# Grouped attention: the norm as four stages of the attention's pipeline instead of a block ahead of it

### What is the reference?

```
h = h + L1_attn(layernorm(h))      # 64 samples, T = 113, D = 256, float32
def L1_attn(x):                    # 16 heads of 64, 4 key/value heads
    q = rope(x @ Wq); k = rope(x @ Wk); v = x @ Wv
    att = softmax(causal(q @ k.T / 8))
    return (att @ v) @ Wo
def layernorm(h): return (h - mean(h)) / sqrt(var(h) + 1e-5)
```

### Which lines change?

The norm block is gone. Its work is done a sample at a time by stages at the head of the attention's pipeline: statistics on VectorE (lag 0), the root on GpSimd (lag 1), scaling on ScalarE (lag 1), transposes on TensorE into the PSUM bank ptr that the turned weights use too, and their copy to SBUF on ScalarE (lag 2). All attention stages move seven steps back (BASE). xnt is a ring of 16 samples (four quads), read at fixed places; the copy of the current sample (xcur) is gone. The loops are unrolled 16 times instead of 8. The weights' loads are issued by ScalarE's queue, the stores four steps later than the residual.

```diff
-        m = Memory(nc, ctx, "g_")
-        xnt = m.sb("xnt", [P, KD, SAMPLES * T])
-        with ExitStack() as inner:
-            n = Memory(nc, inner, "gn_")
-            pt = [n.ps(f"pt{b}", [P, KD, 512]) for b in (0, 1)]
-            norm = Norm(n, xnt, pt)
-            block = inner.enter_context(nc.Block())
-
-            @block.sync
-            def _(sp):
-                norm.sync(sp, h_in)
-
-            @block.gpsimd
-            def _(pool):
-                norm.gpsimd(pool)
-
-            @block.scalar
-            def _(act):
-                norm.scalar(act)
-
-            @block.tensor
-            def _(pe):
-                norm.tensor(pe, idf)
-
-            @block.vector
-            def _(dve):
-                norm.vector(dve)
-
-        with ExitStack() as inner:
-            grouped_attention(nc, Memory(nc, inner, "ga_"), inner, io, idf, xnt, h_in, h_out)
-
-
-def grouped_attention(nc, m, ctx, io, idf, xnt, h_in, h_out):
-    N, LEAD, UNROLL = SAMPLES, 16, 8
+        grouped_attention(nc, Memory(nc, ctx, "ga_"), ctx, io, idf, h_in, h_out)
+
+
+def grouped_attention(nc, m, ctx, io, idf, h_in, h_out):
+    N, LEAD, UNROLL, TILES = SAMPLES, 16, 16, 8
...
-    xcur = [m.sb(f"xcur{b}", [P, KD, T]) for b in (0, 1)]
+    xnt = m.sb("xnt", [P, KD, UNROLL * T])
+    nh = [m.sb(f"nh{b}", [P, D]) for b in range(TILES)]
+    xn = [m.sb(f"xn{b}", [P, D]) for b in range(4)]
+    stats = m.sb("stats", [P, 6])
+    mv = [m.sb(f"mv{b}", [P, 2]) for b in range(4)]
+    consts = m.sb("consts", [P, 3])
+    spare = m.sb("spare", [1, 1])
+    rstd = [m.sb(f"rstd{b}", [P, 1]) for b in range(4)]
+    back = [m.sb(f"back{b}", [P, 1]) for b in range(4)]
...
+    STATS, ROOT, SCALE, XT, BASE = 0, 1, 1, 2, 7
     CORE, EXP, TURN, OUT, END = 5, 6, 7, 8, 9
+    XT_TO_TURN = BASE + TURN - XT
     block = ctx.enter_context(nc.Block())
     scored = psc[0:T, :, 0:C].rearrange("p g (r t) -> p g r t", r=REP)
 
+    def rounds(s, t):
+
+        return 32 * (s // TILES) if isinstance(s, int) else (s - t % TILES) * 4
...
+        def load_norm(s, t):
+            wait(sp, a_xn, s - (TILES - 1))
+            copy_rows(sp, nh[t % TILES], h_in[bass.ds(s, 1), :, :].rearrange("s t d -> (s t) d"), nloaded[t % TILES])
 
         def load(s, t):
-            wait(sp, stored[t], 32 * (s // UNROLL) if isinstance(s, int) else (s - t) * 4)
-            copy_rows(sp, h[t], h_in[bass.ds(s, 1), :, :].rearrange("s t d -> (s t) d"), loaded[t])
+            wait(sp, stored[t % TILES], rounds(s, t))
+            copy_rows(sp, h[t % TILES], h_in[bass.ds(s, 1), :, :].rearrange("s t d -> (s t) d"), loaded[t % TILES])
 
         def store(s, t):
             sp.wait_ge(d_h, s + 1)
-            copy_rows(sp, h_out[bass.ds(s, 1), :, :].rearrange("s t d -> (s t) d"), h[t], stored[t])
-
-        in_steps(sp, [(END, store), (CORE, load)], N, LEAD, UNROLL)
-        for t in range(UNROLL):
-            sp.wait_ge(stored[t], 32 * (N // UNROLL))
+            copy_rows(sp, h_out[bass.ds(s, 1), :, :].rearrange("s t d -> (s t) d"), h[t % TILES], stored[t % TILES])
+
+        in_steps(sp, [(BASE + END + 4, store), (0, load_norm), (BASE + CORE, load)], N, 2 * LEAD, UNROLL)
...
+        def root(s, t):
+            b = t % 4
+            pool.wait_ge(d_st, s * 2 + 2)
+            wait(pool, a_xn, s - 3)
+            pool.tensor_tensor(back[b][0:T, :], mv[b][0:T, 0:1], consts[0:T, 2:3], ALU.mult).then_inc(g_rstd, 1)
+            pool.tensor_tensor(rstd[b][0:T, :], mv[b][0:T, 1:2], consts[0:T, 0:1], ALU.add).then_inc(g_rstd, 1)
+            pool.wait_ge(g_rstd, s * 4 + 2)
+            pool.tensor_tensor(rstd[b][0:T, :], rstd[b][0:T, :], consts[0:T, 1:2], ALU.pow).then_inc(g_rstd, 1)
+            pool.wait_ge(g_rstd, s * 4 + 3)
+            pool.tensor_tensor(back[b][0:T, :], back[b][0:T, :], rstd[b][0:T, :], ALU.mult).then_inc(g_rstd, 1)
...
-        def current(s, t):
-            wait(pool, t_v, s - 1)
-            pool.tensor_copy(xcur[t % 2][:], xnt[:, :, bass.ds(s * T, T)]).then_inc(g_x, 1)
-
...
-        in_steps(pool, [(1, rotate_keys), (1, rotate_queries), (EXP, normal), (CORE, current)], N, LEAD, UNROLL)
+        in_steps(pool, [(BASE + 1, rotate_keys), (BASE + 1, rotate_queries), (BASE + EXP, normal),
+                        (ROOT, root)], N, LEAD, UNROLL)
...
+        for tile, name in ((wq[:].rearrange("p k r a c -> p k (r a c)"), "gwq"),
+                           (wk[:].rearrange("p k a c -> p k (a c)"), "gwk"), (wv[:], "gwv")):
+            act.dma_start(tile, io[name].rearrange("(k p) n -> p k n", p=P)).then_inc(weights, 16)
...
+        def scaled(s, t):
+            act.wait_ge(g_rstd, s * 4 + 4)
+            wait(act, t_xt, s - 3)
+            act.activation(xn[t % 4][0:T, :], nh[t % TILES][0:T, :], ACT.Identity, scale=rstd[t % 4][0:T, 0:1],
+                           bias=back[t % 4][0:T, 0:1]).then_inc(a_xn, 1)
+
+        def normal_turned(s, t):
+            act.wait_ge(t_xt, s + 1)
+            wait(act, t_v, s - (BASE + EXP))
+            act.activation(xnt[:, :, t * T:(t + 1) * T], ptr[:, 0:KD * T].rearrange("p (k t) -> p k t", k=KD), ACT.Copy)\
+                .then_inc(a_xt, 1)
...
-        in_steps(act, [(TURN, turned(0)), (EXP, weigh(0)), (TURN, turned(1)), (EXP, weigh(1)),
-                       (TURN, turned(2)), (TURN, outs(0)), (TURN, turned(3)), (EXP, values), (TURN, outs(1))],
+        in_steps(act, [(BASE + TURN, turned(0)), (BASE + EXP, weigh(0)), (BASE + TURN, turned(1)), (XT, normal_turned),
+                       (BASE + EXP, weigh(1)), (BASE + TURN, turned(2)), (BASE + TURN, outs(0)),
+                       (BASE + TURN, turned(3)), (BASE + EXP, values), (BASE + TURN, outs(1)), (SCALE, scaled)],
                  N, LEAD, UNROLL)
...
-        dve.wait_ge(weights, 144)
+        def normalise(s, t):
+            dve.wait_ge(nloaded[t % TILES], rounds(s, t) + 32)
+            wait(dve, g_rstd, s * 4 - 12)
+            wait(dve, d_st, s * 2)
+            dve.bn_stats(stats[0:T, :], nh[t % TILES][0:T, :]).then_inc(d_st, 1)
+            dve.wait_ge(d_st, s * 2 + 1)
+            dve.memset(spare[:], 0.0)
+            dve.bn_aggr(mv[t % 4][0:T, :], stats[0:T, :]).then_inc(d_st, 1)
...
-        in_steps(dve, [(END, residual), (0, rope_keys), (EXP, inverse), (0, rope_queries), (CORE, shift)],
-                 N, LEAD, UNROLL)
+        in_steps(dve, [(BASE + END, residual), (BASE, rope_keys), (BASE + EXP, inverse), (BASE, rope_queries),
+                       (BASE + CORE, shift), (STATS, normalise)], N, LEAD, UNROLL)
...
-        pe.wait_ge(weights, 144)
-        pe.wait_ge(g_made, 4)
+        pe.wait_ge(g_made, 7)
+
+        def turn_normal(s, t):
+            pe.wait_ge(a_xn, s + 1)
+            wait(pe, a_xt, s)
+            wait(pe, a_tr, (s - XT_TO_TURN) * 4 + 2)
+            for k in range(KD):
+                ins = pe.transpose(ptr[:, k * T:(k + 1) * T], xn[t % 4][0:T, k * P:(k + 1) * P], idf[0:T, 0:T])
+            ins.then_inc(t_xt, 1)
...
+            if isinstance(p, int) and p == 0:
+                pe.wait_ge(weights, 144)
+            pe.wait_ge(a_xt, p + QUAD)
             bank_free(p)
             wait(pe, d_qm, p)
-            project(wk, bass.ds(p * T, C)).then_inc(t_k, 1)
+            project(wk, slice(t * T, t * T + C)).then_inc(t_k, 1)
...
-            project(wq[:, :, r, :, :], bass.ds((p - r) * T, C)).then_inc(t_q, 1)
+            project(wq[:, :, r, :, :], slice((t - r) * T, (t - r) * T + C)).then_inc(t_q, 1)
 
         def project_values(s, t):
-            pe.wait_ge(g_x, s + 1)
             pe.wait_ge(d_qm, turned_by(s + EXP))
             wait(pe, a_v, s)
             for k in range(KD):
-                ins = pe.matmul(px[0:T, 0, 0:KV * DH], xcur[t % 2][:, k, :], wv[:, k, :], start=(k == 0), stop=(k == KD - 1))
+                ins = pe.matmul(px[0:T, 0, 0:KV * DH], xnt[:, k, t * T:(t + 1) * T], wv[:, k, :], start=(k == 0), stop=(k == KD - 1))
...
+                if g == 2:
+                    pe.wait_ge(a_xt, min(s + XT_TO_TURN + 1, N) if isinstance(s, int) else s + (XT_TO_TURN + 1))
...
-        in_steps(pe, [(0, project_keys), (TURN, turn_weights(0)), (CORE, scores(0)), (TURN, turn_weights(1)),
-                      (0, project_queries), (TURN, weighted(0)), (TURN, turn_weights(2)), (CORE, scores(1)),
-                      (TURN, turn_weights(3)), (OUT, output), (EXP, project_values), (TURN, weighted(1))],
-                 N, LEAD, UNROLL)
+        in_steps(pe, [(BASE, project_keys), (BASE + TURN, turn_weights(0)), (BASE + CORE, scores(0)),
+                      (BASE + TURN, turn_weights(1)), (BASE, project_queries), (XT, turn_normal),
+                      (BASE + TURN, weighted(0)), (BASE + TURN, turn_weights(2)), (BASE + CORE, scores(1)),
+                      (BASE + TURN, turn_weights(3)), (BASE + OUT, output), (BASE + EXP, project_values),
+                      (BASE + TURN, weighted(1))], N, LEAD, UNROLL)
```

(70 more changed lines are left out.)

### What does the profiler show before the change?

How to read it: one execution, slowest core, us unless ns; L and a number is a source line. 1 busy time by engine, 2 the same in 40 slices (tenths; PEclk the granted TensorE clock), 3 DMA queues, 4 the chain that set the end, 5 groups by cost and what they waited for, 6 DMA issues and landing times. The chain is left out here.

```text
span 4794.5 us, 58689 instructions
## 1 busy us (share of the span) xinstructions
PE 3755.7 (78%) x17802; PEld 2266.7 (47%) x17802; DVE 3095.7 (65%) x4007; ACT 1871.5 (39%) x3595; POOL 2357.9 (49%) x1729
## 2 busy tenths in 40 slices
PE   5788778777788878765887765999999986099891
PEld 2334333333333333334766653666666655066560
DVE  2998898989989899996566654666666645000112
ACT  4556555555555555541233331333333331021120
POOL 4676676667666677663222223444444421650325
PEclk7889898888889888897688886999999995599995
DMA  2000000000000000002111121000000015362655
GB/s 65 13 21 22 21 18 11 21 21 13 21 21 21 21 18 15 8 8 73 35 31 30 30 60 54 15 16 16 17 17 17 17 33 178 120 205 83 184 155 140
DMA packets 164609, 225.82 MB, mean 47 GB/s; under 512 B 15472, under 2 KB 143152, under 8 KB 164112
## 3 DMA queue, kind: packets, MB, share of 16 engines
q1 hardware_dynamic: 146288, 170.01, 11.6%
q0 software_dynamic: 14592, 40.98, 3.3%
q10 hardware_dynamic: 3488, 11.97, 0.6%
HBM read 144.92 MB, written 77.99 MB: 46 GB/s over the span
## 5 line engine op out<-in xcount | busy, mean ns | idle before, releaser
L324 POOL TENSOR_TENSOR m_dbu<-m_du,m_bs 128x904 f32<-128x904 f32 x512 | 1072.3, 2103 | 478.2 <-DVE m_hs L520 478.0
L520 DVE TENSOR_TENSOR_SCAN m_hs<-m_da,m_dbu 128x904 f32<-128x904 f32 x512 | 1042.2, 2036 | 62.5 <-ACT m_da L455 37.8
L639 PE MATMUL m_py<-m_hs,idf 128*128 128x452 f32 x2048 | 1007.5, 620 | 1.2 <-DVE m_hs L529 1.2
L455 ACT ACTIVATE m_da<-m_delta,m_nega 128x448 f32<-128x448 f32 x1024 | 605.8, 628 | 319.0 <-DVE m_hs L520 308.0
L529 DVE TENSOR_TENSOR m_hs<-m_hs,m_pc 128x904 f32<-128x904 f32 x512 | 560.8, 1095 | 54.4 <-PE m_pc L630 39.2
L639 PEld LDWEIGHTS m_py<-m_hs,idf 128*128 128x128 f32 x2048 | 443.7, 217 | 273.4 <-issue 254.6
L630 PE MATMUL m_pc<-m_bc,m_sel 96*128 96x452 bf16 x512 | 203.3, 397 | 372.8 <-DVE m_hs L529 372.6
L1402 POOL TENSOR_TENSOR ga_pr<-ga_pr,ga_rec 113x1808 f32<-113x1808 f32 x64 | 205.5, 3211 | 558.8 <-DVE ga_rec L1477 558.8
L2008 DVE COPY ex_ans<-ex_pd 128x512 f32<-128x512 f32 x32 | 22.1, 691 | 560.1 <-PE ex_pd L2061 560.1
L1473 DVE TENSOR_REDUCE ga_tot<-ga_pr 113x16 f32<-113x1808 f32 x64 | 130.3, 2036 | 295.4 <-ACT ga_pr L1418 295.4
L630 PEld LDWEIGHTS m_pc<-m_bc,m_sel 96*128 96x128 bf16 x512 | 50.4, 98 | 559.1 <-DVE m_hs L529 540.5
(11 more groups left out here) (258 smaller groups left out, 6670.2 us busy)
## 6 DMA issues: line engine op xcount, KB each, us to landing
ex_wi<-in_ewi SPq DMA_DIRECT2D x16, 1024.0 KB, 5.0
ex_wo<-in_ewo SPq DMA_DIRECT2D x16, 1024.0 KB, 8.2
m_patches<-in_patches SPq DMA_DIRECT2D x16, 768.0 KB, 5.9
places<-en_zero ACTq DMA_DIRECT2D x16, 512.0 KB, 3.2
ex_tok<-places SPq DMA_DIRECT2D x16, 512.0 KB, 9.0
answers<-ex_ans SPq DMA_DIRECT2D x16, 512.0 KB, 9.7
ex_x<-normal POOLq DMA_DIRECT2D x16, 452.0 KB, 4.3
h<-m_fresh SPq DMA_DIRECT2D x16, 448.0 KB
```

What stands on the lines that cost most here:

```text
L324: pool.tensor_tensor(dbu[i % 4][:], du[b][:, 2 * jp:2 * jp + 2].rearrange("p j s t -> p j (s t)"), bs[:, n, :].unsqueeze(1).to_broadcast([ ...
L455: ins = act.activation(da[i % 2][:, j * C:(j + 1) * C].rearrange("p (s t) -> p s t", s=QUAD)[:, :, 1:T], delta[b][:, 2 * jp + j, :, 1:T], ...
L520: dve.tensor_tensor_scan(cell[:].rearrange("p j c -> p (j c)"), da[i % 2][:, 0:2 * C], dbu[i % 4][:].rearrange("p j c -> p (j c)"), 0.0, A ...
L639: ins = pe.matmul(py[:, j, 0:C], idf[:, :], hs[i % 4][:, j, :], start=(n == 0), stop=(n == NS - 1))
```

### How long did it take before?

| what | value |
| --- | --- |
| median of 3 runs | 4793.02 us (4791.06 to 4800.13) |
| the profiled execution's own time | 4796.2 us |
| its span, mean granted clock | 4794.5 us, 0.87 |
| PE / DVE / ACT / POOL busy, whole span | 78% / 65% / 39% / 49% |
| norm block, window 2848 to 2910 us | PE 27.96, DVE 50.94, ACT 15.77, POOL 20.08 us busy; clock 0.51; DMA share 0.44 |
| weights of attention, 2910 to 2930 us | PE 6.26, DVE 1.30 us busy; clock 0.54; DMA share 0.61 |
| eight samples of attention, 3356 to 3472 us | PE 116.00, DVE 69.41, ACT 40.97, POOL 45.75 us busy; clock 1.00; DMA share 0.06 |
| the mixer, the first 17 of 40 slices of the span | PE 5 to 8 tenths busy, clock 7 to 9 tenths |

### What happened to the run time?

Slower: a run takes 4.7% more time than it did.

| what | before | after |
| --- | --- | --- |
| median | 4792.04 us (4 runs) | 5018.02 us (4 runs, 5014.77 to 5020.93) |
| ratio to before | | 1.0468, 95% interval 1.045 to 1.0486 |
| profiled span | 4794.5 us | 5013.1 us |
| mean granted clock | 0.87 | 0.855 |

The change costs 226 us, 4.7%. It was forecast slower, but at 4933 us, and 5018 lies above the whole range of 4850 to 4985.

What follows compares the result with a forecast made beforehand. The prediction took TensorE, busy throughout at full clock, as the limit where the change acts. Its sum was 4793 - 55 (start) + 175 (longer steps) + 20 (clock) = about 4933 us, range 4850 to 4985.

Steps and rivals of the forecast that it cites:

- The start: Between the norm block's first load and the first key projection: 72 us become 15 to 18, saving about 55 us.
- The chain and its lack of slack: ScalarE's second half of exponentials starts 3.3 us later; sum, rotation and output product follow; TensorE waits 3.0 us a step.
- The rival: VectorE's hidden slack absorbs the exponentials' delay; only 19 us of transposes stand against 55: about 4757 us; chance of faster 0.12.
- The step that failed: the clock: TensorE idling some 3 us of 18 lowers its granted clock slightly, as in the mixer: perhaps 15 to 25 us added.
- The forecast's 175: In the 53 steps where both stages run, each grows about 3.3 us, transposes included: 175 us.
- The forecast's 14.5 us for a step: TensorE at full clock is busy for all 116 us of a stretch of eight samples, 14.5 us each.
- The two added transposes: Two more TensorE transposes a sample, from four taking 0.65 us: 0.33 us each sample.

### Why the direction was right and the size wrong

**The main cause.** The change put the copy of the turned norm ahead of the second half of the exponentials on ScalarE, and that copy can only run once TensorE has finished the step's query projection. The exponentials, the sum, the query rotation and so the output product come about 3 us later in every step in which both stages run. With those two stages swapped back and all else of the change kept, the kernel took 4743 us instead of 5018; with the delay of the exponentials alone added to the old kernel, it took 4983 instead of 4792. The norm's work in the pipeline is not the cause. The late output product costs twice: TensorE waits for it 140.5 us in the whole kernel (0.9 before), and the product then runs at a lower clock, busy 350.5 us instead of 236.5.

**The start: right.** Some 55 us were to be saved ahead of the first key projection, which was to begin 15 to 18 us after the first load instead of 72. Measured: 16.1 us instead of 71.8.

**The chain and its lack of slack: right, its size somewhat high.** The forecast was that the second half of the exponentials starts 3.3 us later relative to before, that nothing absorbs this, and that TensorE waits 3.0 us in each of 53 steps, 159 us. Measured: begun 3.70 us after the projection's start instead of 0.64, so 3.06 later, and a wait of 2.72 us; 140.5 us of idle time before the output product in the whole kernel. The rival, that slack in VectorE's chain absorbs the delay and the kernel takes 4757 us, did not come true; its time is close to what the kernel takes when the order is mended, 4743, as that sum too has the saved start and no delay.

The Trainium skill, page "Perfetto Trace Analysis", section "Tensor Engine Instruction (MATMUL, LD_WEIGHTS)", states that ScalarE and VectorE execute strictly first in, first out. By that statement a stage that waits holds all behind it; this trace agrees: ScalarE was idle for 2.70 us up to the copy's start at 3615.01, while the input of the exponentials behind it was there by 3609.96, when their first half, which needs the same input, began.

**The step that failed: the clock.** The prediction gave "a small drop" of the clock 15 to 25 us in all, by analogy with the mixer, where TensorE is 5 to 8 tenths busy at a granted clock of 0.7 to 0.9. It did not price what the clock does to the work right behind the wait. TensorE idles here in one piece each step, and the 3.7 us product behind it then took 5.2 to 6.7 us. The granted clock over one of 6.72 us was 0.53, near the lower level of 1.2 GHz, and over one of 5.24 us 0.69, so at the lower level for a part of it. Over the kernel the same products were busy 350.5 us instead of 236.5, so 114 us where 20 were forecast. Filling the wait with repeated transposes brought the clock of a long stretch back from 0.88 to 0.99 and the products' busy time to 237.9 us, and took 116 us off the time, nearly the same number by another way.

The Trainium skill, page "TensorE: Matmul & The Clock Gate", section "What's actually happening", states that the throttled state is the default and that activity releases it. The stretches agree: 0.53 in the product behind the wait, 1.00 in the busy 14.2 us that follow it. The forecast took the drop as a small mean where it was a fall to half speed in the very work that the wait had already delayed.

**What the terms add up to.** With 114 in place of 20 the forecast sum is 4793 - 55 + 175 + 114 = 5027 us, against 5018 measured. That it comes so close is in part luck: with the measured wait, 4792 - 56 + 140 + 114 = 4990, and 28 us are assigned to no term. The forecast's 175 held 17 us for the added transposes; whether they cost that in the changed kernel is not shown, and with the order mended the steps did not grow by them. The forecast's 14.5 us for a step are also too low: the stretch of 116 us that was taken for eight samples holds 112 of their 128 matrix products of the output, and four steps took 60.80 us, 15.2 us each. No term of the sum rests on it. In the changed kernel four steps took 81.91 us, 20.5 each.

**A smaller miss.** The two added transposes were priced at 0.33 us a step. They take 0.36 us in the trace, but with the order mended four steps take 60.82 us (output products at 3562.48 and 3623.30) against 60.80 before (3565.46 and 3626.26). The work beside them is shorter there: the output product spans 3.62 us instead of 3.71, and the instruction behind the query projection starts 3.05 us after it instead of 3.14. Whether the fixed addresses of the ring do that was not tried.

### What carries over to other kernels?

When a new stage is set into an in-order engine's list, ask what it waits for and what stands behind it. Its own time (0.36 us here) says nothing; it made everything behind it wait until a TensorE instruction that used to run beside it had ended. Where TensorE was saturated, price a new wait twice: the wait, and the work behind it at a lower clock. Here that was 140 + 114 us; with the same delay put into the old kernel it was 142 + 39 us, so the second price was anywhere from a quarter of the first to most of it. And a change that moves work into a pipeline may be right while its place in one list is wrong: swapping two stages turned 5018 into 4743 us.

### What did the runs show of the hardware?

- Waits of nearly one length can leave the clock alone or halve it. With 2.49 to 2.63 us, in the old kernel with the exponentials delayed, the output product took 3.71 us in seven of ten steps (granted clock 1.00 over one of them) and 5.24 to 6.70 in three (0.54 over one of 6.67); with 2.72 to 2.84 us, in the changed kernel, it took 5.24 to 6.72 us in all nine whole products between 3515 and 3686 us. Why the shorter wait so often left the clock alone is not settled: the length differs, but so does the work around it.
- TensorE's extra work can shorten a kernel: 16 needless transposes a step, about 1.6 us, made it 116 us faster, because they kept the clock up for the product behind them (0.99 instead of 0.88 over 600 us, the product 3.68 to 3.71 us long again).
